# Which engine forms the input terms of a selective scan: nine states scaled by ScalarE and two multiplied by VectorE, in a new order, with data loaded ahead

## The chip, the cores and the metric

The kernel runs on one core of one Trainium2 chip. The metric is the device time of the whole program in microseconds (us); the median of repeated runs is compared. All times of an engine below are counted from the start of the profiled execution's span.

## The reference, cut to what matters

The program is four layers in a row: a selective scan (Mamba), a top-2 mixture of experts, an attention layer and a second mixture of experts. The change touches the first layer alone. Its core, with 4 sequences of 1024 steps, 512 channels d and 16 states n:

```python
xz = hidden_states @ in_proj_w
x, z = jnp.split(xz, 2, axis=-1)
x = silu(causal_conv4(x) + conv_b)
dt_low, Bm, Cm = jnp.split(x @ x_proj_w, [64, 80], axis=-1)
dt = softplus(dt_low @ dt_proj_w + dt_bias)
A = -jnp.exp(A_log)
# for each step t:
h = exp(dt_t[:, :, None] * A) * h + dt_t[:, :, None] * B_t[:, None, :] * u_t[:, :, None]
y_t = einsum('bdn,bn->bd', h, C_t)
# then:
y = (y + D_param * x) * silu(z)
return y @ out_proj_w
```

So each state n needs a decay exp(dt A_n), an input term ("drive") du B_n with du = dt x, a scan over time, a product with C_n, and a sum over the states, to which D x (the skip term) is added.

## The kernel before, in words

The layer has two stages, each a block with one instruction stream per engine; the engines meet by semaphores only.

**The front** (`norm_front`) goes over eight chunks of 512 tokens in a software pipeline: step q does the head of chunk q (projection, convolution, silu of x and z), the middle of chunk q-1 (B, C, dt's low rank), the tail of chunk q-2 (softplus, du). Results go to DRAM: z, x, dt, du, and B and C as rows of `bc`. Tail work on GpSimd (POOL) is dt (L658), du = dt x (L664) and, at L640, `weigh_x`: x times D, in place. SyncE (SP) issues all transfers in program order; the store of x of chunk c waits for `dx_done`. Before the front closes, SP waits for all stores of x, z and bc, and for all of dt and du but the last chunk's.

**The scan** (`mamba_scan`) runs 16 groups, batch b times channel block m (128 channels on the partitions, 1024 steps along the free dimension). A group has 16 states, s = 0 to 15; unit u counts them through. Per unit:

- ScalarE (ACT): `decay`, exp(dt a), 128x1024, into one of seven ring buffers (L1238).
- The drive, made in one of four ways, into a pair of PSUM banks, pairs alternating with s: **by VectorE**: TensorE broadcasts B (L1041), VectorE multiplies by du (`times_b`, L1319); **by ScalarE**: eight 128x128 tiles of the turned du are each scaled by a column of B (`scale`, L1227), then TensorE turns them back (L1015); **by diagonals**: TensorE multiplies the turned du by eight diagonal matrices of B, loaded from DRAM (L1025); **by GpSimd**: du times a broadcast B (L1445).
- VectorE (DVE): the scan (L1334). GpSimd: times C (L1458). TensorE (PE): eight transposes that sum into PSUM (L1063, `sum_states`).

Each engine's order is written out. TensorE, in its loop for s, first makes the drive of state s+1 (waiting until state s-1 is scanned), then at s = 13 and 14 turns the next group's du in two halves (L1006), at s = 4 and 5 turns the previous group's gated y back in two halves (L1076), does a part of the previous batch's output projection (L1093), and last sums state s-3; ahead of state 0's sum stands the skip term (`skip_term`, L1052), which waits for the gate of the group before. ScalarE, at s, does the decay, then the scaling for the ScalarE state after s, then at s = 5 and 6 the copy of the turned y (`copy_back`, L1250), at s = 13 and 14 the copy of the next group's turned du (`take_du`, L1215). VectorE does the gate (y times silu z, L1344) ahead of scan 3. The lines that set ScalarE's order:

```python
if s in ACT_S[:-1]:
    scale(b, m, by_act(s) + 1, first)
if back_half(m, s - 1) is not None and not first:
    copy_back(*((b, m - 1) if m else (b - 1, MT - 1)), back_half(m, s - 1), TB)
...
if s in (TURN, TURN + 1):
    take_du(nb, nm, s - TURN)
if s == max(TURN + 1, ACT_S[-1]):
    scale(nb, nm, 0, False)
```

Early in the scan's first group SP loads twelve rows of C and three of the four sets of diagonals; four rows of C, one set of diagonals and the first dt and du were loaded in the front's last two steps (`FirstGroup`). X holds the layer's input; in the scan its parts serve as buffers.

Of the kernel before, what the change touches and what calls it, by code (L numbers as in the profile page):

```python
# [14 lines left out]
P = 128  # L15
# [74 lines left out]
SCAN_POOL, SCAN_ACT, SCAN_DIAG = (4,), (1, 3, 5, 7, 9, 11, 13, 15), (2, 6, 10, 12)  # L90
# [10 lines left out]
EARLY_C = 4  # L101


class FirstGroup:


    def __init__(self, n):
        self.kept = n.sb("kept", [P, EARLY_C + 2, SEQ])
        self.c_in = [n.sem(f"c_in{i}") for i in range(EARLY_C)]
        self.b_in, self.diag_in = n.sem("b_in0"), n.sem("diag_in0")  # L110
# [12 lines left out]
def norm_front(nc, g, load_from, bc_parts, dram, weights, for_scan, early):  # L123
    with ExitStack() as ctx:  # L124
# [3 lines left out]
        rows_of, a_neg, d_par, _, scan_loads = for_scan  # L128
# [40 lines left out]
        dx_done = n.sem("dx_done")  # L169
# [31 lines left out]
        def _(sp):  # L201
# [28 lines left out]

            for q in STEPS:
                if q == HB + 2:
# [5 lines left out]
                if q == NCH:  # L238
                    sp.wait_ge(in_psum, 2 * MT * NCH)
                    sp.wait_ge(t_psum, 2 * NCH)  # L240
                    sp.wait_ge(diag_set, 16 * len(SCAN_DIAG))
# [4 lines left out]
                    for s in range(2):  # L246
                        load_c(s)
                    sp.dma_start(early.kept[:, EARLY_C, :], dram["diag"][0, 0:P * SEQ].rearrange("(p t) -> p t", t=SEQ)
                                 ).then_inc(early.diag_in, 16)
# [5 lines left out]
                if tail(q):  # L255
                    c = q - 2
                    if c < NCH - 1:
# [4 lines left out]
                        sp.wait_ge(dx_done, MT * (c + 1))  # L262
                        sp.dma_start(chunk_of("x", c), xc[:, c % XS, :, :]).then_inc(out_x[c % XS], 16)
                    else:
# [5 lines left out]
                        sp.wait_ge(dx_done, MT * (c + 1))  # L270
                        sp.dma_start(chunk_of("x", c), xc[:, c % XS, :, :]).then_inc(out_x[c % XS], 16)
# [115 lines left out]
        def _(act):  # L387
# [17 lines left out]
            def silu_conv(q, m):  # L405
                act.wait_ge(conv_step, NTAP * (MT * q + m + 1))
                if m == 0 and q >= XS:
                    act.wait_ge(out_x[q % XS], 16 * (q // XS))
                act.activation(xc[:, q % XS, m, :], conv[:, m, :], ACT.Silu).then_inc(silu_x, 1)
# [218 lines left out]
        def _(pool):  # L628
# [10 lines left out]
            def weigh_x(c, m):  # L639
                pool.tensor_scalar(xc[:, c % XS, m, :], xc[:, c % XS, m, :], d_par[:, m:m + 1], None, ALU.mult).then_inc(dx_done, 1)  # L640

            normalise(1)
            scan_loads.wait(pool)
            for q in STEPS:
# [5 lines left out]
                if c == NCH - 1:  # L650
                    for m in range(MT):
                        pool.wait_ge(last_du, m + 1)
                        weigh_x(c, m)
# [11 lines left out]
                for m in range(MT):  # L665
                    pool.wait_ge(du_done, MT * c + m + 1)
                    weigh_x(c, m)
# [42 lines left out]
def mamba_scan(nc, g, load_from, bc_parts, dram, weights, early, odd_rows, xn_rows, x_rows):  # L710
    with ExitStack() as ctx:
        n = Names(nc, ctx, "scan")
        PS, X, ident = g["PS"], g["X"], g["ident"]
        _, a_neg, _, w_out, _ = weights
# [8 lines left out]
        c_all = n.sb("c_all", [P, NST - EARLY_C, SEQ])  # L723
# [2843 lines left out]
```

## Time and profile before

| what | value |
|---|---|
| median of 3 runs | 2468.07 us (2466.24 to 2468.62) |
| the profiled execution's own time | 2466.96 us |
| its span, first to last instruction | 2465.2 us |
| VectorE busy over the span | 1707.5 us (69%) |
| ScalarE busy | 1330.7 us (54%) |
| GpSimd busy | 1382.8 us (56%) |
| TensorE matmuls busy | 2140.0 us (87%) |

Busy time is the union of an engine's instructions; consecutive instructions overlap a little, so the distance of two starts is less than a duration. Matmul ends are modelled. The shares are averages over stages with different limits; the scan, which the change is about, lies between 249 and 932 us.

### The profile page before, as it was taken

The page shows a single profiled execution, that of the slowest core. Times are in us where ns is not written, and L with a number is a line of the kernel's source. Part 1 is how long each engine was busy: PE and PEld are TensorE (multiplying, and loading weights), DVE is VectorE, ACT ScalarE, POOL GpSimd, SP SyncE. Part 2 cuts the span into 40 slices and gives each one's busy share as a digit, 9 for nine tenths or more (in the row PEclk, how much of TensorE's full clock was granted, in tenths as well). Part 3 has the DMA queues.
Part 4 walks back from the last instruction along what each step waited for, and adds up shares of the span by engine and source line. Part 5 has one row for each costly group of instructions (what it writes and reads, how often), then busy time and mean ns, then how long its engine had stood idle before and what let it go on. Part 6 is the DMA issues. An engine that isn't in the chain of part 4 may idle for free. (4 is left out here: it accounts for less than half of the span.)

```text
span 2465.2 us, 39071 instructions
## 1 busy us (share of the span) xinstructions
PE 2140.0 (87%) x13374; PEld 1482.7 (60%) x13375; DVE 1707.5 (69%) x2616; ACT 1330.7 (54%) x2582; POOL 1382.8 (56%) x1056
## 2 busy tenths in 40 slices
PE   8893787988888895899967699999998379999998
PEld 3341677878887884799964334433435246666666
DVE  7997899999999997555557889998994741111100
ACT  5675899888888884322224456666665111111110
POOL 1776899989999992577746223333334023333333
PEclk9997999999999998899987799999999689999999
DMA  5447546127216226544446623334312513333322
GB/s 171 139 173 274 190 132 231 65 65 240 62 68 222 69 78 208 123 72 71 72 89 139 144 44 70 71 83 83 71 48 68 187 44 72 69 73 74 70 52 26
DMA packets 203218, 265.00 MB, mean 107 GB/s; under 512 B 50530, under 2 KB 148642, under 8 KB 202915
## 3 DMA queue, kind: packets, MB, share of 16 engines
q1 hardware_dynamic: 173778, 223.81, 30.3%
q0 software_dynamic: 29280, 39.11, 9.9%
q8 instruction: 94, 1.54, 0.3%
q14 instruction: 66, 0.53, 0.1%
HBM read 176.87 MB, written 92.74 MB: 109 GB/s over the span
## 5 line engine op out<-in xcount | busy, mean ns | idle before, releaser
L1334 DVE TENSOR_TENSOR_SCAN scan_ring<-scan_ring,banks 128x1024 f32<-128x1024 f32 x240 | 539.1, 2275 | 22.7 <-PE banks L1025 5.6
L1458 POOL TENSOR_TENSOR scan_ring<-scan_ring,scan_c_all 128x1024 f32<-128x1024 f32 x192 | 449.1, 2374 | 30.8 <-DVE scan_ring L1334 30.5
L2588 ACT ACTIVATE attn_pt<-banks 128x1024 f32<-128x1024 f32 (+3 forms) x384 | 290.8, 810 | 170.0 <-PE banks L2536 168.2
L2479 POOL TENSOR_SCALAR_AFFINE_SELECT attn_pt<-attn_pt 128x256 f32<-128x256 f32 x256 | 102.7, 407 | 330.4 <-ACT attn_pt L2588 327.6
L1063 PE MATMUL banks<-all_ident,scan_ring 128*128 128x128 f32 x2048 | 266.0, 273 | 0.0
L3375 POOL DMA_INDIRECT out<-ffn_y,ffn_ids x64 | 105.3, 1646 | 268.4 <-DVE ffn_y L3324 257.3
L3324 DVE TENSOR_TENSOR ffn_y<-banks,ffn_gates 128x512 f32<-128x512 f32 x31 | 21.5, 692 | 328.0 <-PE banks L3063 321.3
L2610 DVE TENSOR_REDUCE attn_m_lo<-banks 128x1 f32<-128x512 f32 (+3 forms) x368 | 225.0, 654 | 28.3 <-PE banks L2501 22.0
L1063 PEld LDWEIGHTS banks<-all_ident,scan_ring 128*128 128x128 f32 x2048 | 234.9, 141 | 10.2
L2501 PE MATMUL banks<-attn_K,attn_Q 96*128 96x512 bf16 (+3 forms) x768 | 232.4, 340 | 7.0 <-DVE attn_mask L2600 5.9
L3047 PE MATMUL banks<-ffn_xgT,ffn_w 128*128 128x512 f32 x512 | 229.1, 599 | 0.8 <-ACT ffn_xgT L3116 0.8
L3063 PE MATMUL banks<-ffn_w,ffn_hT 128*128 128x256 f32 x1024 | 228.6, 380 | 0.0
L3063 PEld LDWEIGHTS banks<-ffn_w,ffn_hT 128*128 128x128 f32 x1024 | 191.9, 190 | 28.5 <-issue 4.3
L2536 PE MATMUL banks<-attn_Q,attn_K 99*128 99x512 bf16 (+3 forms) x768 | 183.3, 327 | 1.4 <-ACT attn_pt L2588 1.2
L3123 ACT ACTIVATE ffn_hT<-banks 128x1024 f32<-128x1024 f32 x64 | 65.5, 1024 | 210.6 <-PE banks L3047 210.6
L2501 PEld LDWEIGHTS banks<-attn_K,attn_Q 96*128 96x128 bf16 x768 | 73.0, 98 | 162.2 <-DVE attn_m_lo L2610 68.5
L1458 POOL TENSOR_TENSOR scan_ring<-scan_ring,mamba_kept 128x1024 f32<-128x1024 f32 x64 | 150.1, 2370 | 32.4 <-DVE scan_ring L1334 32.4
L2552 PE MATMUL banks<-attn_pt,attn_v_all 128*32 128x512 f32 (+3 forms) x1536 | 163.6, 498 | 0.8 <-POOL attn_pt L2479 0.6
L3047 PEld LDWEIGHTS banks<-ffn_xgT,ffn_w 128*128 128x128 f32 x512 | 96.1, 191 | 107.6 <-issue 106.9
L1227 ACT ACTIVATE scan_scaled<-mamba_duT,mamba_bT 128x128 f32<-128x128 f32 x512 | 156.0, 391 | 0.0
L1227 ACT ACTIVATE all_X<-mamba_duT,mamba_bT 128x128 f32<-128x128 f32 x512 | 155.9, 391 | 0.0
L1238 ACT ACTIVATE scan_ring<-mamba_dt,mamba_a_neg 128x1024 f32<-128x1024 f32 x120 | 132.8, 1139 | 18.0 <-PEq L124 18.0
(372 smaller groups left out, 4278.2 us busy)
## 6 DMA issues: line engine op xcount, KB each, us to landing
scan_c_all<-scratch_bc SPq DMA_DIRECT2D x48, 512.0 KB, 13.5
ffn_w<-in_e_w SPq DMA_DIRECT2D x16, 1024.0 KB, 5.5
attn_Q<-scratch_q SPq DMA_DIRECT2D x96, 128.0 KB, 4.1
mamba_kept<-scratch_bc SPq DMA_DIRECT2D x20, 512.0 KB, 8.0
scratch_z<-front_zs SPq DMA_DIRECT2D x8, 1024.0 KB, 6.5
scratch_x<-front_xc SPq DMA_DIRECT2D x8, 1024.0 KB, 4.3
scan_xc<-scratch_x SPq DMA_DIRECT2D x16, 512.0 KB, 5.0
scan_zs<-scratch_z SPq DMA_DIRECT2D x16, 512.0 KB, 4.0
```

The lines of the kernel that those rows point to most:

```text
L1063: mm = pe.matmul(PS[:, YB + t // 4, t % 4 * P:(t % 4 + 1) * P], ring[:, u % RING, t * P:(t + 1) * P], ident[:, :], is_transpose=True, star ...
L1227: op = act.activation(scaled_of(k)[:, t, :], duT[:, t, :], ACT.Copy, scale=bT[:, t, i:i + 1])
L1238: act.activation(to, dt[m % 2][:, :], ACT.Exp, scale=a_neg[:, m, s:s + 1]).then_inc(decayed, 1)
L1334: dve.tensor_tensor_scan(own, decay, drive, 0.0, ALU.mult, ALU.add).then_inc(scanned, 1)
L1458: pool.tensor_tensor(own, own, c_of(s), ALU.mult).then_inc(weighed, 1)
L2501: mm = pe.matmul(PS[:, k % NSB, at:at + width], Q[0:KR, kv, j0 + z, tile * P:(tile + 1) * P], K[0:KR, kv, k0:k0 + width], start=True, stop ...
L2536: mm = pe.matmul(PS[:, ST + 2 * pair + z, 0:BANK - lo], K[:, kv, kb * P:(kb + 1) * P], Q[:, kv, 2 * pair + z, h * BANK + lo:(h + 1) * BANK ...
L2552: mm = pe.matmul(PS[j * VW:(j + 1) * VW, OB, lo:BANK], v_all[:, b * KB + kb, kv, :], pt[:, (NSTEP * w + x) % 4, j, 0:BANK - lo], start=kb ...
L2588: act.activation(pt[:, at % 4, 2 * pair:2 * pair + 2, 0:width], PS[:, ST + 2 * pair:ST + 2 * pair + 2, 0:width], ACT.Exp, scale=HD ** -0.5 ...
L2610: dve.tensor_reduce(dst, PS[:, k % NSB, 0:nj * width].rearrange("p (j x) -> p j x", j=nj), AX, ALU.max).then_inc(piece_read, 1)
L3047: mm = pe.matmul(PS[:, HB + (hp % 2) * 2 + i, :], w1[:, s, k, (2 * hp + i) * P:(2 * hp + i + 1) * P], xgT[:, pr, k, :], start=k == 0, stop ...
L3063: mm = pe.matmul(PS[:, XB if by_half and hf else YB + z, hf * DM:(hf + 1) * DM], hT[:, pr, c, j * P:(j + 1) * P], w2[:, s, c, :], start=c ...
```

## The change

Drives by ScalarE are now states 0, 1, 3, 5, 7, 8, 10, 12, 14 (nine, with 0, 1 and 7, 8 next to each other); by diagonals 2, 6, 9, 11; by GpSimd 4; by VectorE 13 and 15 (two). Before: ScalarE 1, 3, 5, 7, 9, 11, 13, 15; diagonals 2, 6, 10, 12; GpSimd 4; VectorE 0, 8, 14. GpSimd no longer weighs x by D in the front; x is stored as soon as its silu is done, and TensorE's skip term multiplies by a diagonal matrix of D (`d_diag`, made by GpSimd at the scan's start) instead of the identity. C of states 4 to 6 and the three other sets of diagonals are loaded in the front's steps 6 and 7, into parts of X; the seven units meant are those of C 0 to 6. The normalised rows at the end of the scan that lay in those buffers go to other ones, and the reload of X waits for seven weighted units of the last group.

```diff
-SCAN_POOL, SCAN_ACT, SCAN_DIAG = (4,), (1, 3, 5, 7, 9, 11, 13, 15), (2, 6, 10, 12)
+SCAN_POOL, SCAN_ACT, SCAN_DIAG = (4,), (0, 1, 3, 5, 7, 8, 10, 12, 14), (2, 6, 9, 11)
-EARLY_C = 4
+EARLY_C, IN_X = 4, 3
...
             for q in STEPS:
+                if q == NCH - 2:
+                    sp.wait_ge(norm_pool, TC * (NCH - 1))
+                    sp.wait_ge(diag_set, 16 * len(SCAN_DIAG))
+                    for i in range(1, len(SCAN_DIAG)):
+                        sp.dma_start(in_x(i - 1), dram["diag"][i, 0:P * SEQ].rearrange("(p t) -> p t", t=SEQ)
+                                     ).then_inc(early.diag_in[i], 16)
+                if q == NCH - 1:
+                    for i in range(IN_X):
+                        s = EARLY_C + i
+                        sp.dma_start(in_x(4 + i), dram["bc"][NST + s:NST + s + 1, 0:SEQ].to_broadcast([P, SEQ])
+                                     ).then_inc(early.c_in[s], 16)
...
-                        sp.wait_ge(dx_done, MT * (c + 1))
-                        sp.dma_start(chunk_of("x", c), xc[:, c % XS, :, :]).then_inc(out_x[c % XS], 16)
...
                 if head(q):
+                    sp.wait_ge(silu_x, MT * (q + 1))
+                    sp.dma_start(chunk_of("x", q), xc[:, q % XS, :, :]).then_inc(out_x[q % XS], 16)
                     sp.wait_ge(z_done, MT * (q + 1))
...
-                for m in range(MT):
-                    pool.wait_ge(du_done, MT * c + m + 1)
-                    weigh_x(c, m)
...
             def reload_x():
                 for i in range(2):
                     sp.wait_ge(pair_out[i], 16 * LAST // 4)
+                sp.wait_ge(weighed, unit(BATCH - 1, MT - 1, EARLY_C + IN_X))
...
-            for s in range(EARLY_C, NST):
-                if s + 1 in SCAN_DIAG:
-                    load_diag(0, by_diag(s + 1))
+            for s in range(EARLY_C + IN_X, NST):
                 load_c(0, s)
...
             def turn_scaled(b, m, s, u):
-                pe.wait_ge(scanned, u - 1)
+                if u > 1:
+                    pe.wait_ge(scanned, u - 1)
...
             def skip_term(b, m):
-                if G:
+                if G == 0:
+                    pe.wait_ge(d_made, MT)
+                else:
                     pe.wait_ge(gated, HALVES * G)
                 pe.wait_ge(x_in, 16 * (G + 1))
                 for t in range(TPB):
-                    mm = pe.matmul(PS[:, YB + t // 4, t % 4 * P:(t % 4 + 1) * P], xc[:, t * P:(t + 1) * P], ident[:, :],
-                                   is_transpose=True, start=t % 4 == 0, stop=False, skip_group_check=True)
+                    mm = pe.matmul(PS[:, YB + t // 4, t % 4 * P:(t % 4 + 1) * P], xc[:, t * P:(t + 1) * P], d_diag[:, m, :],
+                                   start=t % 4 == 0, stop=False, skip_group_check=True)
...
+            for m in range(MT):
+                pool.tensor_scalar(d_diag[:, m, :], ident[:, :], d_par[:, m:m + 1], None, ALU.mult).then_inc(d_made, 1)
             groups(pool, group)
```

## Rows read from the trace of the kernel before

**Rows 1.** busy time of each engine in one group's stretch (us, count), TensorE clock, DMA

```profile
635.00:678.00 43.00, 38.05 (x312) 35.38 (x311) 41.80 (x23) 38.52 (x85) 40.12 (x18) 1.00 0.22 58
```

**Rows 2.** waits of the scan: who waited for whom, total, times, longest

```profile
ACT mamba_duT L1215 <- PE banks L1006: 37.6, 30, 2.9
ACT scan_yz_kept L1250 <- PE banks L1076: 29.6, 22, 2.3
```

**Rows 3.** VectorE's timeline of the scan: start, duration, line, operation

```profile
299.83 1.22 DVE L1344 TENSOR_TENSOR scan_zs<-banks,scan_zs 128x1024 f32<-128x1024 f32 x1 [0.32 <-PE banks L1063]
...
424.34 1.23 DVE L1344 TENSOR_TENSOR scan_zs<-banks,scan_zs 128x1024 f32<-128x1024 f32 x1 [0.32 <-PE banks L1063]
...
898.25 1.22 DVE L1344 TENSOR_TENSOR scan_zs<-banks,scan_zs 128x1024 f32<-128x1024 f32 x1 [1.19 <-PE banks L1063]
...
927.75 4.46 DVE L1334 TENSOR_TENSOR_SCAN scan_ring<-scan_ring,banks 128x1024 f32<-128x1024 f32 x2
```

**Rows 4.** the same timeline, inside one group

```profile
624.36 1.21 DVE L1319 TENSOR_TENSOR banks<-mamba_du,banks 128x1024 f32<-128x1024 f32 x1
625.67 2.29 DVE L1334 TENSOR_TENSOR_SCAN scan_ring<-scan_ring,banks 128x1024 f32<-128x1024 f32 x1
...
638.80 1.22 DVE L1344 TENSOR_TENSOR scan_zs<-banks,scan_zs 128x1024 f32<-128x1024 f32 x1
639.94 2.28 DVE L1334 TENSOR_TENSOR_SCAN scan_ring<-scan_ring,banks 128x1024 f32<-128x1024 f32 x1
642.13 2.26 DVE L1334 TENSOR_TENSOR_SCAN scan_ring<-banks,scan_ring 128x1024 f32<-128x1024 f32 x1
```

**Rows 5.** ScalarE's timeline of the same group

```profile
626.45 0.60 ACT L1215 ACTIVATE mamba_duT<-banks 128x512 f32<-128x512 f32 x1 [1.33 <-PE banks L1006]
626.95 1.14 ACT L1238 ACTIVATE scan_ring<-mamba_dt,mamba_a_neg 128x1024 f32<-128x1024 f32 x1
627.99 2.43 ACT L1227 ACTIVATE scan_scaled<-mamba_duT,mamba_bT 128x128 f32<-128x128 f32 x8
630.33 2.18 ACT L1238 ACTIVATE scan_ring<-scan_dt,mamba_a_neg 128x1024 f32<-128x1024 f32 x2
...
647.04 0.60 ACT L1250 ACTIVATE scan_yz_kept<-banks 128x512 f32<-128x512 f32 x1 [1.57 <-PE banks L1076]
```

**Rows 6.** TensorE's matmuls of the same group

```profile
628.01 0.60 PE L1041 MATMUL banks<-mamba_bc_parts,mamba_pick 96*128 96x512 bf16 x2 [0.72 <-DVE scan_ring L1334]
...
640.08 1.09 PE L1052 MATMUL banks<-all_ident,scan_xc 128*128 128x128 f32 x8 [0.51 <-DVE scan_zs L1344]
...
644.54 2.02 PE L1025 MATMUL banks<-all_X,mamba_duT 128*128 128x128 f32 x16
646.40 0.60 PE L1076 MATMUL banks<-all_ident,scan_zs 128*128 128x128 f32 x4
```

**Rows 7.** SyncE's transfers between the two stages

```profile
236.71 0.36 SPq L271 DMA_DIRECT2D scratch_x<-front_xc  x1
248.91 0.34 SPq L898 DMA_DIRECT2D scan_c_all<-scratch_bc  x1
```

**Rows 8.** transfers from 236 to 249 us: size, us to landing

```profile
scratch_x<-front_xc SPq DMA_DIRECT2D x1, 1024.0 KB, 11.6
```

**Rows 9.** VectorE's timeline in the front's last steps

```profile
185.76 1.22 DVE L556 TENSOR_SCALAR front_w<-front_u 128x2048 f32<-128x2048 f32 x1
...
205.44 1.60 DVE L556 TENSOR_SCALAR front_w<-front_u 128x2048 f32<-128x2048 f32 x1
...
234.73 0.46 DVE L625 TENSOR_SCALAR mamba_a_neg<-mamba_a_neg 128x64 f32<-128x64 f32 x1
```

**Rows 10.** GpSimd's timeline there

```profile
200.34 7.17 POOL L640 TENSOR_SCALAR front_xc<-front_xc,mamba_d_par 128x512 f32<-128x512 f32 x4
```

**Rows 11.** VectorE's timeline, the first group's state 14

```profile
286.97 4.46 DVE L1334 TENSOR_TENSOR_SCAN scan_ring<-scan_ring,banks 128x1024 f32<-128x1024 f32 x2
```

More of the change, by code:

```diff
@@ L109, in __init__ @@
         self.c_in = [n.sem(f"c_in{i}") for i in range(EARLY_C)]
-        self.b_in, self.diag_in = n.sem("b_in0"), n.sem("diag_in0")
+        self.b_in, self.diag_in = n.sem("b_in0"), [n.sem(f"diag_in{i}") for i in range(len(SCAN_DIAG))]
+        self.c_in += [n.sem(f"c_in{i}") for i in range(EARLY_C, EARLY_C + IN_X)]
         self.out_dt, self.out_du = n.sem("out_dt"), n.sem("out_du")
@@ L168, in norm_front @@
         last_dt, last_du = n.sem("last_dt"), n.sem("last_du")
-        dx_done = n.sem("dx_done")
         block = ctx.enter_context(nc.Block())
@@ L229, in load_c, with in_x @@
                              ).then_inc(early.c_in[s], 16)
+            def in_x(slot):
+                return X[:, 4 * slot:4 * slot + 4, :].rearrange("p a c -> p (a c)")
             for q in STEPS:
+                if q == NCH - 2:
[9 more added lines that the diff above has]
+                                     ).then_inc(early.c_in[s], 16)
                 if q == HB + 2:
@@ L248, in _ @@
                     sp.dma_start(early.kept[:, EARLY_C, :], dram["diag"][0, 0:P * SEQ].rearrange("(p t) -> p t", t=SEQ)
-                                 ).then_inc(early.diag_in, 16)
+                                 ).then_inc(early.diag_in[0], 16)
                 if q == NCH + 1:
@@ L664, in _ @@
                     pool.tensor_tensor(du[:, m, :], lw[:, m, :], xc[:, c % XS, m, :], ALU.mult).then_inc(du_done, 1)
-                for m in range(MT):
-                    pool.wait_ge(du_done, MT * c + m + 1)
-                    weigh_x(c, m)
 def scan_weights(n, g):
@@ L713, in mamba_scan @@
         PS, X, ident = g["PS"], g["X"], g["ident"]
-        _, a_neg, _, w_out, _ = weights
+        _, a_neg, d_par, w_out, _ = weights
         POOL_S, ACT_S = SCAN_POOL, SCAN_ACT
@@ L722, in mamba_scan @@
         xc, zs = n.sb("xc", [P, SEQ]), n.sb("zs", [P, TPB, P])
-        c_all = n.sb("c_all", [P, NST - EARLY_C, SEQ])
+        d_diag = n.sb("d_diag", [P, MT, P])
+        c_all = n.sb("c_all", [P, NST - EARLY_C - IN_X, SEQ])
         ring = n.sb("ring", [P, RING, SEQ])
@@ L728, in mamba_scan @@
         dt_in = [early.dt_in, n.sem("dt_in1")]
-        x_in, z_in, x_used = n.sem("x_in"), n.sem("z_in"), n.sem("x_used")
+        x_in, z_in, d_made, x_used = n.sem("x_in"), n.sem("z_in"), n.sem("d_made"), n.sem("x_used")
         b_psum = n.sem("b_psum")
-        c_in = early.c_in + [n.sem(f"c_in{i}") for i in range(EARLY_C, NST)]
+        c_in = early.c_in + [n.sem(f"c_in{i}") for i in range(EARLY_C + IN_X, NST)]
         b_in = [early.b_in]
         decayed, scanned, weighed, summed = (n.sem(x) for x in ("decayed", "scanned", "weighed", "summed"))
-        diag_in = [early.diag_in] + [n.sem(f"diag_in{i}") for i in range(1, NG)]
+        diag_in = early.diag_in
         diag_set, diag_bu = n.sem("diag_set"), n.sem("diag_bu")
@@ L766, in c_of, with rows_slot @@
         def c_of(s):
-            return early.kept[:, s, :] if s < EARLY_C else c_all[:, s - EARLY_C, :]
+            if s < EARLY_C:
+                return early.kept[:, s, :]
+            if s < EARLY_C + IN_X:
+                k = 4 * (4 + s - EARLY_C)
+                return X[:, k:k + 4, :].rearrange("p a c -> p (a c)")
+            return c_all[:, s - EARLY_C - IN_X, :]
+        def rows_slot(q):
+            return yz_kept[:, 0, q - EARLY_C, :] if EARLY_C <= q < EARLY_C + IN_X else c_of(q)
         def in_x(slot):
@@ L784, in xn_of @@
         def xn_of(t):
-            return c_of(t // 4)[:, (t % 4) * DM:(t % 4 + 1) * DM]
+            return rows_slot(t // 4)[:, (t % 4) * DM:(t % 4 + 1) * DM]
         def xnT_of(k, chunk):
```

18 lines of the change are left out of this document (6 added, 12 removed).

## The prediction

> **What bounds the kernel now.** I read the summary of the engines first, then the stretch that the diff touches: two stages, the front (0 to 248.9 us) and the scan (248.9 to 932.2 us). Everything later is not touched and keeps its time. In the scan no engine is full: in 43.00 us, about one group of sixteen states, VectorE works 41.80, GpSimd 40.12, ScalarE 38.52 and TensorE 38.05 us [rows 1]. The reader is to see that four engines stand within 4 us of each other, so a saving on one is worth only as much as the next chain allows. ScalarE's free time is not free to use: most of it stands in front of two kinds of instruction, the copies of the turned du (L1215, 37.6 us) and of the turned y (L1250, 29.6 us), both waiting for TensorE [rows 2]. TensorE in turn waits for a scan or for the gate. These are round trips from VectorE through TensorE to ScalarE, and they stay as long as the order of the work stays.
>
> Period of a group, from the gates (L1344): first gate at 299.83, fourth at 424.34, last at 898.25, last scan over at 927.75 + 4.46 = 932.21 [rows 3]. That is 41.50 us a group in batch 0 (three) and 43.08 us after it (eleven); from the first scan instruction to the first gate it is 50.92 us, from the last gate to the end 33.96 us.
>
> **Unit prices**, all start to start. VectorE: scan 2.19 (639.94 to 642.13), its end 2.29 after its start, times_b 1.31 (624.36 to 625.67), gate 1.22 [rows 4]. ScalarE: decay 1.04 (626.95 to 627.99), the eight scalings of one state 2.34 (627.99 to 630.33), a copy from a bank 0.50 (626.45 to 626.95); a decay ends 1.14 after its start [rows 5], and I let VectorE take it 0.03 later, an estimate a little under the 0.05 that TensorE takes after a scan (625.67 + 2.29 to 628.01) [rows 4, 6]: 1.17. TensorE: eight transposes 1.09 and one diagonal drive 2.02, of which 0.16 is a modelled tail (644.54 to 646.40 is 1.86), two broadcasts 0.60, so 0.45 without the tail; from a turn back to ScalarE's copy 0.64 (646.40 to 647.04) [rows 5, 6].
>
> **The change, part by part.**
>
> *State moved from VectorE to ScalarE.* VectorE loses one times_b a group (1.31 us). ScalarE gains one set of scalings (2.34 us), TensorE loses two broadcasts and gains eight transposes (about 0.9 against 0.45). So per group ScalarE owes 16 x 1.04 + 9 x 2.34 + 4 x 0.50 = 39.7 us, VectorE 16 x 2.19 + 2 x 1.31 + 1.2 = 38.9 us, both under the present period. That alone would look like a gain. But ScalarE issues in order, so I walk one group, with zero at the end of the scan of state 13, E13:
>
> 1. TensorE's broadcast for state 15 waits for E13, then half 1 of du is turned, then ScalarE copies it: 0.05 + 0.45 + 0.64 = 1.14. (Between the half turn and the broadcast nothing else is issued.) Behind that copy in ScalarE's queue: scale(0), decay(15), decay(0), scale(1), decay(1), scale(3), decay(2). decay(2) starts at 1.14 + 0.50 + 3 x 2.34 + 3 x 1.04 = 11.78, scan 2 at 12.95. VectorE alone would be there at 9.97 (two scans, one times_b, two scans). Before, there were two sets of scalings in this stretch, and VectorE came last. Scan 15 is late in the same stretch, because scale(0) now stands ahead of decay(15).
> 2. Gate at 12.95 + 2.19 = 15.14, over at 16.36. From the gate's end to ScalarE's second copy of y it took 7.02 before (638.80 + 1.22 to 647.04) [rows 4, 5]: skip term, sum, drive, half a turn, sum, drive, half a turn. The skip term doubles (below, +0.93), TensorE's small wait for scan 3 inside the chain goes (about -0.4). So 7.5, and the copy comes at 23.9.
> 3. Behind that copy: decay(7), scale(8), decay(8), scale(10), decay(9), decay(10), scale(12), decay(11). The last starts at 23.9 + 0.50 + 4 x 1.04 + 3 x 2.34 = 35.5, scan 11 at 36.7.
> 4. Scans 11 and 12, times_b 13, scan 13: 2.19 + 2.19 + 1.31 + 2.29 = 7.98. E13 again at 44.7.
>
> So the period is 44.7 us in batch 0. Later batches add the output projection of the batch before; before, that cost 43.08 - 41.50 = 1.58 a group. Here it falls partly into TensorE's waits, and its cost lies between nothing and 1.58; I take the middle, 0.75: 45.45.
>
> *Skip term with a diagonal of D.* Eight transposes become eight plain matmuls of the same size. The nearest row is the diagonal drive, which shows 16 records for eight such matmuls and 2.02 against 1.09: +0.93 a group [rows 6]. Bounds: nothing (TensorE waits after the gate anyway; but nothing else of the chain can start) and four times a transpose set. Value 0.93, as its shape and type are those of the row. By the Trainium skill, TensorE: Matmul & The Clock Gate, Terms, transpose mode is four times as fast for FP32; the trace shows about twice. By the Trainium skill's factor this term would be about 2.8 and not 0.93, and the sum 28 us longer.
>
> *GpSimd's weighting leaves the front.* The last store of x stood at the end of the front: issued at 236.71, landing 11.6 later at 248.3, and the scan began 0.6 after it [rows 7, 8]. Now that store is issued before the z store of its own step, and the front ends with VectorE's last instruction (234.73 + 0.46) [rows 9] and the issue of the last du store, about 235.6, as the last dt and du stores are waited for inside the scan. With the same 0.6 the scan starts at 236.2: -12.7. In the steps before, VectorE's pass over w takes 1.60 where the weighting runs beside it (200.34 + 7.17) and 1.22 where it does not [rows 9, 10]. Normalising moves into the freed time in most steps, so I count only the last two steps, some 0.6 each: -1.3, between nothing and 3. Front: -14.
>
> *Six loads moved ahead.* Three diagonal and three C loads go to SP's queue in steps 6 and 7. They wait for the last normalising, which is GpSimd's work of step 5, and for the diagonal writes of step 4, so I put nothing on them. Cover: SP has until the next dt store. C 7 to 15 are issued at the scan's start and the first is needed some 20 us later, in a queue shorter by six transfers. Without that cover each would cost VectorE its lateness once, not per group.
>
> *The start of the scan.* State 0 is now a scaled state: nothing of VectorE precedes ScalarE. ScalarE alone needs 8 x 2.34 + 11 x 1.04 = 30.2 to decay(11), so E13 at 30.2 + 1.17 + 7.98 = 39.3, first gate at 54.4 (before 50.9): +3.5. (Before, E13 stood at 286.97 - 1.23, 36.8 after the start [rows 11].) The diagonals of D on GpSimd (four instructions of 128 columns) lie under ScalarE's first two sets; GpSimd has nothing to do until the first scan ends. The reload of X waits for seven weighted states of the last group; that lies under the nine that follow.
>
> **Sum.** First gate +3.5; batch 0: 3 x (44.7 - 41.5) = +9.6; later: 11 x (45.45 - 43.08) = +26.1; end: 44.7 - 15.1 + 5.7 = 35.3 against 33.96, +1.3. Scan +40.5, front -14: +26.5. On the profiled execution's 2466.96 us that is 2493.5, rounded to 2494; the median of the runs is 1.1 us above that execution.
>
> **The rivals.**
> - *ScalarE's second copy of y does not pin it* (the turn back comes early enough). Then ScalarE runs on from decay(2): 33.84 to decay(11), period 43.0, later 43.75. Sum 3.5 + 4.5 + 7.4 - 14 = +1.4: 2468. For it: the wait is only 1.57 us [rows 5]. Against: the gate itself comes later.
> - *The other side: VectorE stays the bound.* If decay(2) is out by E13 + 8.8 and not 11.8, each group saves its 1.31: -21 - 14, 2432. For it: ScalarE has 4.5 us free of 43 [rows 1]. Against: that time lies ahead of copies, not among the scalings. It decides at three sets of scalings against two between the du copy and scan 2.
> - *The skip term costs four transpose sets*, about 3.7 instead of 1.86: 15 x 1.85 more, 2522. The diagonal drive's row speaks against it [rows 6]. The factor that the Trainium skill, TensorE: Matmul & The Clock Gate, Terms, gives is this case.
> - *The front does not end early*: the close of the front still waits for the last stores. They are 2 MB shorter in queue; I take 5 for 14: 2503.
>
> **How the numbers follow.** Forecast 0.58, front not early 0.12, no pin 0.12, VectorE the bound 0.10, dear skip term 0.08. About 0.2% (5 us) is what a measurement can tell. Faster is the VectorE case, 0.10; same is most of the no-pin case, 0.10; slower the rest, 0.80. The range 2465 to 2511 leaves out the VectorE case and the dear skip term; the forecast's own range is 2484 to 2506, from the bounds of the projection (11 x 0.75 either way) and of the front.
>
> **What would show it.** Right: gates 44.5 to 46 us apart; VectorE idle several us a group, released by ScalarE's decay at scans 15, 2 and 11; ScalarE waiting for L1076's successor as long as before; scan starting near 236; skip term at 2.0. Wrong: VectorE without idle time, gates 42 us apart or less, or a scan start near 244.

## The result, and the profile after

| | median | runs | ratio to the kernel before |
|---|---|---|---|
| before | 2468.35 us | 4 (2466.24 to 2468.91) | |
| changed | 2508.57 us | 4 (2503.30 to 2513.02) | 1.0164 [1.0143, 1.0184] |

The changed kernel is slower by 1.6%: 40 us at the medians. Its profiled execution took 2503.30 us, its span 2501.6 us, so the traces show 36.4 us of the 40. The two traces divide as follows (the later layers are counted from the first instruction that routes tokens, 967.58 us before and 999.55 us after).

| stretch, us | before | forecast | after |
|---|---|---|---|
| start of the scan (ScalarE's first decay) | 248.92 | -14 | 227.84, -21.1 |
| scan's start to first gate | 50.9 | +3.5 | 55.8, +4.9 |
| batch 0, three groups | 124.5 | +9.6 | 136.7, +12.2 |
| later, eleven groups | 473.9 | +26.1 | 506.4, +32.5 |
| last gate to the scan's end | 34.0 | +1.3 | 36.4, +2.4 |
| scan's end to routing | 35.4 | 0 | 36.4, +1.0 |
| the rest, unchanged code | 1497.6 | 0 | 1502.1, +4.4 |
| sum | 2465.2 | +26.5 | 2501.6, +36.4 |

Lines have moved: the scan is L1347, the gate L1357, decay L1251, scaling L1240, the copy of du L1228, the copy of y L1263, turning scaled du L1026, the diagonal drive L1036, the skip term L1065, the sum L1076.

**A group of the scan.** The first fence is VectorE's timeline of the changed kernel between two gates of batch 0, answering to [rows 3, 4]; each row is start, duration, line, operation and, in brackets, the idle time before it with what ended it.

```profile
283.64 1.22 DVE L1357 TENSOR_TENSOR scan_zs<-banks,scan_zs 128x1024 f32<-128x1024 f32 x1 [0.32 <-PE banks L1076]
...
297.34 2.29 DVE L1347 TENSOR_TENSOR_SCAN scan_ring<-scan_ring,banks 128x1024 f32<-128x1024 f32 x1 [0.95 <-ACT scan_ring L1251]
300.71 9.03 DVE L1347 TENSOR_TENSOR_SCAN scan_ring<-scan_ring,banks 128x1024 f32<-128x1024 f32 x4 [1.08 <-ACT scan_ring L1251]
309.65 1.21 DVE L1332 TENSOR_TENSOR banks<-scan_du,banks 128x1024 f32<-128x1024 f32 x1
310.96 4.46 DVE L1347 TENSOR_TENSOR_SCAN scan_ring<-scan_ring,banks 128x1024 f32<-128x1024 f32 x2
315.34 1.21 DVE L1332 TENSOR_TENSOR banks<-scan_du,banks 128x1024 f32<-128x1024 f32 x1
318.54 6.71 DVE L1347 TENSOR_TENSOR_SCAN scan_ring<-scan_ring,banks 128x1024 f32<-128x1024 f32 x3 [1.99 <-ACT scan_ring L1251]
326.34 2.29 DVE L1347 TENSOR_TENSOR_SCAN scan_ring<-scan_ring,banks 128x1024 f32<-128x1024 f32 x1 [1.09 <-ACT scan_ring L1251]
328.54 1.20 DVE L1357 TENSOR_TENSOR scan_zs<-banks,scan_zs 128x1024 f32<-128x1024 f32 x1
```

The second is ScalarE's timeline of the same stretch, from the second copy of y and from the second copy of du on, answering to [rows 5].

```profile
292.29 0.60 ACT L1263 ACTIVATE scan_yz_kept<-banks 128x512 f32<-128x512 f32 x1 [1.47 <-PE banks L1089]
...
303.96 2.17 ACT L1251 ACTIVATE scan_ring<-scan_dt,mamba_a_neg 128x1024 f32<-128x1024 f32 x2
...
314.39 0.60 ACT L1228 ACTIVATE mamba_duT<-banks 128x512 f32<-128x512 f32 x1 [1.32 <-PE banks L1016]
315.02 2.44 ACT L1240 ACTIVATE scan_scaled<-mamba_duT,mamba_bT 128x128 f32<-128x128 f32 x8
317.37 1.14 ACT L1251 ACTIVATE scan_ring<-scan_dt,mamba_a_neg 128x1024 f32<-128x1024 f32 x1
318.42 1.13 ACT L1251 ACTIVATE scan_ring<-mamba_dt,mamba_a_neg 128x1024 f32<-128x1024 f32 x1
319.45 2.43 ACT L1240 ACTIVATE all_X<-mamba_duT,mamba_bT 128x128 f32<-128x128 f32 x8
321.79 1.14 ACT L1251 ACTIVATE scan_ring<-mamba_dt,mamba_a_neg 128x1024 f32<-128x1024 f32 x1
322.83 2.43 ACT L1240 ACTIVATE scan_scaled<-mamba_duT,mamba_bT 128x128 f32<-128x128 f32 x8
325.17 2.17 ACT L1251 ACTIVATE scan_ring<-mamba_dt,mamba_a_neg 128x1024 f32<-128x1024 f32 x2
```

The reader is to see the new queue: between the copy of du and decay 2 (325.17) stand three sets of scalings, and VectorE, done with scan 1 at 325.25, stands idle 1.09 us until scan 2. The gate waits for nothing but scan 2, so it is ScalarE's queue that sets it. Scan 15 waits 1.99 us in the same place.

The waits of the scan, added up, answer to [rows 2] (engine and line that waited, for whom, us in total, times, longest):

```profile
DVE scan_ring L1347 <- ACT scan_ring L1251: 65.1, 56, 2.0
...
ACT mamba_duT L1228 <- PE banks L1016: 44.0, 27, 2.4
...
ACT scan_yz_kept L1263 <- PE banks L1089: 28.6, 23, 2.3
```

VectorE now waits 65.1 us for decays; between 270 and 910 us alone it is 60.8, and was 3.1 before. ScalarE's own waits in front of the copies are about as large as before or larger: 44.0 us (37.6) and 28.6 us (29.6).

**The clock.** Groups of one kind come in two lengths. The first fence has the busy time by engine from gate to gate (stretch, length, busy time with count of TensorE's matmuls, its weight loads, VectorE, ScalarE and GpSimd, TensorE's granted clock, DMA share, GB/s), answering to [rows 1]. The second has two groups of the kernel before, at the same place of two batches; then come two stretches of 3 us right behind one gate of the changed kernel, and TensorE's matmuls there.

```profile
328.54:373.42 44.88, 35.55 (x300) 32.80 (x300) 39.06 (x21) 40.14 (x93) 39.73 (x18) 1.00 0.14 48
...
511.20:558.39 47.19, 41.29 (x320) 38.04 (x320) 39.81 (x21) 41.77 (x96) 41.38 (x19) 0.96 0.16 57
...
696.14:741.74 45.60, 39.69 (x320) 36.45 (x320) 39.76 (x21) 40.19 (x93) 39.78 (x18) 1.00 0.18 59
```
```profile
553.79:596.58 42.79, 36.60 (x298) 33.81 (x298) 40.81 (x22) 37.50 (x92) 38.82 (x18) 0.96 0.77 263
...
726.02:768.80 42.78, 34.96 (x298) 32.30 (x298) 40.80 (x21) 37.49 (x91) 38.83 (x18) 1.00 0.78 267
```
```profile
373.42:376.42 3.00, 1.75 (x12) 1.75 (x13) 3.00 (x3) 3.00 (x6) 3.00 (x2) 0.89 0.00 0
376.42:379.42 3.00, 3.00 (x18) 3.00 (x17) 2.57 (x2) 2.56 (x9) 3.00 (x2) 0.54 0.00 0
```
```profile
284.92 2.05 PE L1065 MATMUL banks<-scan_d_diag,scan_xc 128*128 128x128 f32 x16 [1.37 <-DVE scan_zs L1357]
...
374.67 2.84 PE L1065 MATMUL banks<-scan_d_diag,scan_xc 128*128 128x128 f32 x16 [1.92 <-DVE scan_zs L1357]
377.30 1.92 PE L1076 MATMUL banks<-all_ident,scan_ring 128*128 128x128 f32 x8
```

The stretches 511.20 and 696.14 have the same matmuls (320) and the same VectorE work; at clock 0.96 the group is 1.59 us longer. In the other fall shown, clock 0.54 means that TensorE ran nearly all of that stretch at the lower of its two levels, 1.2 instead of 2.4 GHz: the same skip term took 2.84 us instead of 2.05, the sum behind it 1.92 instead of 1.04 (the same sum behind the skip term of 284.92). TensorE had stood idle 1.92 us just before. Five of the fourteen periods have 0.96, before it was one. That one cost nothing: 42.79 us against 42.78 at clock 1.00. So a fall does not have one price. By the Trainium skill, TensorE: Matmul & The Clock Gate, Part 1, the clock is low by default and activity releases it; the trace agrees in that its clock fell behind an idle stretch, but an idle stretch of the same length stands ahead of the skip term at 329.79 (1.93 us), without a fall.

**The front.** VectorE's last front instruction, SyncE's last store of du and the scan's first load answer to [rows 7, 9]. Ahead of them stand casts of 32x512 with and without GpSimd at work beside VectorE (its rows in the third fence). The last fence has the cast of the kernel before that stands where the one at 195.70 does now; there it runs beside the weighting [rows 10].

```profile
195.70 0.41 DVE L584 CAST mamba_bc_parts<-front_xd 32x512 bf16<-32x512 f32 x1
...
205.62 1.22 DVE L584 CAST mamba_bc_parts<-front_xd 32x512 bf16<-32x512 f32 x1
...
226.45 0.19 DVE L637 TENSOR_SCALAR mamba_a_neg<-mamba_a_neg 128x64 f32<-128x64 f32 x1
```
```profile
226.56 0.47 SPq L280 DMA_DIRECT2D scratch_du<-front_du  x1
227.83 0.43 SPq L910 DMA_DIRECT2D scan_c_all<-scratch_bc  x1
```
```profile
190.67 4.97 POOL L669 TENSOR_TENSOR front_du<-front_lw,front_xc 128x512 f32<-128x512 f32 x4
204.06 5.58 POOL L663 TENSOR_TENSOR front_lw<-front_lw,front_less 128x512 f32<-128x512 f32 x4 [8.42 <-ACT front_lw L455]
```
```profile
201.34 0.83 DVE L572 CAST mamba_bc_parts<-front_xd 32x512 bf16<-32x512 f32 x1
```

GpSimd is done at 195.64 and idle until 204.06; the cast at 195.70 takes 0.41 us, the same cast at 205.62, beside a GpSimd multiplication that both kernels have, 1.22 us. Beside the weighting it took 0.83 us, and this loss is gone. The Trainium skill, SBUF — State Buffer, SBUF: two separate sides, says that VectorE and GpSimd share one pair of ports, which a GpSimd instruction, or a VectorE instruction in a two-port mode or with two SBUF inputs, holds as a lock for its whole length. The 0.81 us lost at 205.62 is less than one of GpSimd's four multiplications (5.58 / 4 = 1.40), which agrees; in which mode the cast ran, no trace shows.

### The profile page after: what moved, and what is told of

Same layout as the page of the kernel before. It is cut to its first block and busy times, and to the rows that moved or that the text cites. A ratio compares the mean times of both kernels' runs of the same rounds, so it can differ in the third digit from the quotient of the medians.

```text
span 2501.6 us, 39621 instructions
## 1 busy us (share of the span) xinstructions
PE 2179.9 (87%) x13598; PEld 1521.1 (61%) x13599; DVE 1681.7 (67%) x2599; ACT 1369.4 (55%) x2714; POOL 1332.8 (53%) x1028
## 5 line engine op out<-in xcount | busy, mean ns | idle before, releaser
L1347 DVE TENSOR_TENSOR_SCAN scan_ring<-scan_ring,banks 128x1024 f32<-128x1024 f32 x240 | 540.2, 2277 | 98.6 <-ACT scan_ring L1251 65.1
L1471 POOL TENSOR_TENSOR scan_ring<-scan_ring,scan_c_all 128x1024 f32<-128x1024 f32 x144 | 338.8, 2372 | 85.6 <-DVE scan_ring L1347 85.2
L1076 PE MATMUL banks<-all_ident,scan_ring 128*128 128x128 f32 x2048 | 269.8, 276 | 0.1
L1076 PEld LDWEIGHTS banks<-all_ident,scan_ring 128*128 128x128 f32 x2048 | 237.7, 143 | 7.9 <-POOL scan_ring L1471 0.5
L3078 PE MATMUL banks<-ffn_w,ffn_hT 128*128 128x256 f32 x1024 | 228.6, 380 | 0.0
L1240 ACT ACTIVATE all_X<-mamba_duT,mamba_bT 128x128 f32<-128x128 f32 x576 | 175.3, 388 | 0.3
L1240 ACT ACTIVATE scan_scaled<-mamba_duT,mamba_bT 128x128 f32<-128x128 f32 x576 | 175.4, 388 | 0.2
L1784 PE MATMUL banks<-ffn_xgT,ffn_w_own 128*128 128x128 f32 x1152 | 142.2, 278 | 0.0
```

Source lines behind the costliest of these rows:

```text
L1076: mm = pe.matmul(PS[:, YB + t // 4, t % 4 * P:(t % 4 + 1) * P], ring[:, u % RING, t * P:(t + 1) * P], ident[:, :], is_transpose=True, star ...
L1240: op = act.activation(scaled_of(k)[:, t, :], duT[:, t, :], ACT.Copy, scale=bT[:, t, i:i + 1])
L1347: dve.tensor_tensor_scan(own, decay, drive, 0.0, ALU.mult, ALU.add).then_inc(scanned, 1)
L1471: pool.tensor_tensor(own, own, c_of(s), ALU.mult).then_inc(weighed, 1)
L1784: mm = pe.matmul(hidden(s, c), w1_own[:, s % 2, k, c * P:(c + 1) * P], xgT[:, s % 2, k, :], start=k == 0, stop=k == KC - 1, skip_group_che ...
L3078: mm = pe.matmul(PS[:, XB if by_half and hf else YB + z, hf * DM:(hf + 1) * DM], hT[:, pr, c, j * P:(j + 1) * P], w2[:, s, c, :], start=c ...
```

## The experiments

All but one kernel are edits of the changed one. Two theories stood at the start: (T) the states cost the time, because three sets of scalings stand between the copy of du and decay 2, and the rest of the change (front, loads, skip term) gains about 14 us; (R) something else costs it: the number of ScalarE's states, the dearer skip term, or the loads. The table has the times and the stretches that the verdicts rest on; "rest" is all that follows the scan's end. The ratios are to runs of the kernel before that were taken beside each kernel, so they differ a little from the quotient of the medians.

| kernel | median us | ratio | scan's start | scan | rest |
|---|---|---|---|---|---|
| before (profiled) | | | 248.9 | 683.3 | 1533.0 |
| changed | 2508.57 | 1.0164 [1.0143, 1.0184] | 227.8 | 735.3 | 1538.5 |
| old states | 2454.23 | 0.9939 [0.9925, 0.9952] | 228.4 | 689.1 | 1535.9 |
| new states alone | 2521.42 | 1.0209 [1.0193, 1.0224] | 248.2 | 731.9 | 1545.7 |
| other order of nine | 2471.48 | 1.0004 [0.9995, 1.0014] | 228.0 | 702.9 | 1540.5 |
| scaling behind decay 15 | 2498.61 | 1.0113 [1.0097, 1.0128] | 228.6 | 729.3 | 1540.1 |
| y turned back later | 2493.74 | 1.0104 [1.0089, 1.0120] | 228.3 | 721.1 | 1537.6 |
| skip term by transposes | 2500.34 | 1.0119 [1.0104, 1.0135] | 228.3 | 732.0 | 1541.7 |
| matmuls as filler | 2501.29 | 1.0133 [1.0117, 1.0148] | 227.4 | 732.1 | 1539.5 |
| old states, late skip term | 2456.93 | 0.9952 [0.9938, 0.9965] | 228.4 | 690.6 | 1538.1 |
| old states, skip by transposes | 2449.48 | 0.9922 [0.9905, 0.9938] | 228.8 | 683.8 | 1535.5 |
| old states, y turned back later | 2451.91 | 0.9924 [0.9907, 0.9940] | 228.5 | 683.2 | 1540.9 |

**Old states** (the change without its new states).

```diff
-SCAN_POOL, SCAN_ACT, SCAN_DIAG = (4,), (0, 1, 3, 5, 7, 8, 10, 12, 14), (2, 6, 9, 11)
+SCAN_POOL, SCAN_ACT, SCAN_DIAG = (4,), (1, 3, 5, 7, 9, 11, 13, 15), (2, 6, 10, 12)
```

> The changed kernel with the old assignment of states (eight by ScalarE, three by VectorE); the front, the early loads and the skip term through D's diagonal stay. Theory (ScalarE's queue, loaded with a third set of scalings between the du copy and scan 2, sets the period): the scan goes back to about 41.5 to 43.1 us a group, at most 0.9 more where the longer skip term shows, and the front's 21 us stay: 2447 to 2460, some 50 us under the changed kernel. Rival (the skip term or the buffers in X cost the time): gates stay 45 to 46 apart and the time stays above 2490.

2454.23 us: as T has it. The front's gain stays, the periods fall to 41.65 us in batch 0, and all fourteen are at clock 1.00. The dearer skip term and the early loads are in this kernel too, so neither can be the main loss. One group of it by engine (columns as above):

```profile
278.61:320.26 41.65, 34.67 (x294) 32.28 (x294) 40.23 (x20) 37.74 (x86) 39.65 (x18) 1.00 0.64 170
```

VectorE is busy 1.17 us more than in the changed kernel's group of 44.88 us, by the multiplication that is back, and the group is 3.2 us shorter.

**New states alone** (the kernel before with the new states; waits on scans 0 and on dt moved with them).

```diff
-SCAN_POOL, SCAN_ACT, SCAN_DIAG = (4,), (1, 3, 5, 7, 9, 11, 13, 15), (2, 6, 10, 12)
+SCAN_POOL, SCAN_ACT, SCAN_DIAG = (4,), (0, 1, 3, 5, 7, 8, 10, 12, 14), (2, 6, 9, 11)
...
-                pe.wait_ge(scanned, u - 1)
+                if u > 1:
+                    pe.wait_ge(scanned, u - 1)
...
-                if s == 0:
+                if s == BY_DVE[0]:
```

> The kernel before with only the states laid out anew; front, early loads and skip term stay as they were. Theory (the states alone slow the scan, the front alone gains): scan about 44 us longer than before, front as before: 2506 to 2516. Rival (the slowing comes from the other parts): 2468 to 2475.

2521.42 us, 5 above T's range and far from the rival's. The states alone lengthen the scan by 48.6 us, where T said 44. The rest of the excess of its trace is not in the scan: what follows it, unchanged code, took 12.7 us longer than before.

**Another order of nine** (as many ScalarE and VectorE states; the pair 0, 1 is gone, and two sets stand ahead of decay 2).

```diff
-SCAN_POOL, SCAN_ACT, SCAN_DIAG = (4,), (0, 1, 3, 5, 7, 8, 10, 12, 14), (2, 6, 9, 11)
+SCAN_POOL, SCAN_ACT, SCAN_DIAG = (4,), (1, 3, 5, 7, 8, 10, 12, 13, 15), (2, 6, 9, 11)
```

> The changed kernel with the same numbers of states (nine by ScalarE, two by VectorE) in another order: ScalarE 1, 3, 5, 7, 8, 10, 12, 13, 15, VectorE 0 and 14, so that two and not three sets of scalings stand between the second du copy and scan 2. Theory (place of the scalings): by the same walk scan 2 at 11.55, the period 42.0 to 42.4 in batch 0, about 2.5 under the changed kernel's, 15 times: 2466 to 2476. Rival (a ninth set is too much wherever it stands): period still 44.5 to 46, 2500 to 2510.

2471.48 us, as T has it: the place of the scalings costs most of the time, not their number. Of the 46.2 us by which the scan of the changed kernel is longer than with the old states, 32.4 are gone and 13.8 are left. ScalarE's timeline from the second copy of du on:

```profile
308.13 0.60 ACT L1228 ACTIVATE mamba_duT<-banks 128x512 f32<-128x512 f32 x1
308.63 1.14 ACT L1251 ACTIVATE scan_ring<-scan_dt,mamba_a_neg 128x1024 f32<-128x1024 f32 x1
309.67 2.44 ACT L1240 ACTIVATE scan_scaled<-mamba_duT,mamba_bT 128x128 f32<-128x128 f32 x8
312.00 2.18 ACT L1251 ACTIVATE scan_ring<-mamba_dt,mamba_a_neg 128x1024 f32<-128x1024 f32 x2
314.08 2.43 ACT L1240 ACTIVATE all_X<-mamba_duT,mamba_bT 128x128 f32<-128x128 f32 x8
316.43 2.17 ACT L1251 ACTIVATE scan_ring<-mamba_dt,mamba_a_neg 128x1024 f32<-128x1024 f32 x2
```

Decay 2 starts 8.30 us after the copy instead of 10.78, and VectorE's scans 0 to 2 run without a gap. The period is 42.78 us, still above the 41.65 of eight states. What is left stands ahead of scans 8, 9 and 14, which wait 0.95, 1.08 and 0.52 us for decays; in the changed kernel scans 8 and 9 wait as long. In both kernels the sets of 8 and 10 stand ahead of decay 9, behind the second copy of y, where the old states have one set. That this is the cause was not tested. One kind of group, at a change of batch, is as long as in the changed kernel (46.0 to 46.9 us at clock 0.96), which T did not foresee. In the first of them scans 14 and 15 wait 2.25 and 1.37 us for decays that stand behind the copies of du, and ScalarE waits 1.00 and 2.02 us for TensorE ahead of these copies.

**Scaling behind decay 15** (the next group's first scaling moved one decay back).

```diff
-                    if s == max(TURN + 1, ACT_S[-1]):
+                    if s == NST - 1:
```

> The changed kernel with the scaling of the next group's state 0 moved behind decay 15. Theory (the work up to decay 2 counts, not its order): scan 15 is no longer late, by 1.5 to 2 us, but scan 2 is later by as much; the period stays at 44.9 to 47 and the time within 5 us of the changed kernel's 2508. Rival (decay 15 waiting behind that scaling is the loss): 1.5 to 2 us a group, 24 to 30 us faster, 2480.

2498.61 us, 5 below T's range; the rival's 24 to 30 us did not come. Scan 15's wait of 1.99 us is gone, but the wait comes back ahead of scans 0, 1 and 2 (0.53, 1.06 and 1.09 us), decay 2 starts 10.63 us after the copy instead of 10.78, and the periods of batch 0 are 44.74, 44.73 and 45.17 us. So one late scan less is worth next to nothing where the last of the queue sets the gate: at clock 1.00 the later groups are 0.15 us shorter than those of the same place in the changed kernel. The first gate came 1.2 us earlier and the third period was 1.8 us shorter; why the medians differ by 10 us is not explained by these alone.

**Y turned back later** (the turn back at states 6 and 7 instead of 4 and 5, the projection's parts moved on).

```diff
-        BACK = 4
+        BACK = 6
...
-        OUT0 = 7
+        OUT0 = 8
...
-            return (6, 8, 12, 14)[i]
+            return (9, 10, 12, 14)[i]
```

> The changed kernel with the turn back of y two units later on TensorE and ScalarE (and the output projection one unit later). Theory (the second copy of y holds ScalarE back and with it decays 7 to 11): the copy comes after scale 8 and decay 7, scan 11 about 1.2 us earlier, 15 times: about 18 us faster than the changed kernel, 2488 to 2494. Rival (ScalarE's own work sets the period, the copies only fill gaps): no change, 2498 to 2510.

2493.74 us, as expected. VectorE's waits for decays between 270 and 910 us fall from 60.8 to 44.8 us, and the mean period from 46.03 to 45.18 in the later batches. The edit moves the projection's parts as well, so that gain is not the copy's alone. But batch 0 has no projection, and there too the periods are shorter: 44.30 and 44.33 us, though at clock 0.96. So the copy of y is the second pin of the chain, as the prediction had it, but not the larger one.

**Skip term by transposes** (D left out of the result).

```diff
-                    mm = pe.matmul(PS[:, YB + t // 4, t % 4 * P:(t % 4 + 1) * P], xc[:, t * P:(t + 1) * P], d_diag[:, m, :],
-                                   start=t % 4 == 0, stop=False, skip_group_check=True)
+                    mm = pe.matmul(PS[:, YB + t // 4, t % 4 * P:(t % 4 + 1) * P], xc[:, t * P:(t + 1) * P], ident[:, :],
+                                   is_transpose=True, start=t % 4 == 0, stop=False, skip_group_check=True)
```

> The changed kernel with the skip term as eight transposes again; this leaves out the multiplication by D. Theory: the chain from the gate to ScalarE's second copy of y gets 0.4 to 0.9 us shorter and the period with it, 15 times: 6 to 14 us faster than the changed kernel, 2494 to 2502. Rival (the doubled skip term is the main cost): back to 2450 to 2470. Rival (it is hidden): no change, 2508.

2500.34 us, as expected. Groups at clock 1.00 are 44.49 and 45.17 us where the changed kernel has 44.90 and 45.60: 0.4 us a group, not the 0.93 of the instruction itself.

**Matmuls as filler** (sixteen transposes of the identity at the end of each group, which nothing reads).

```diff
+                    if s == NST - 1 and not last:
+                        pe.wait_ge(duT_made, HALVES * (b * MT + m + 2))
+                        for i in range(16):
+                            pe.transpose(PS[:, TB, i % 4 * P:(i % 4 + 1) * P], ident[:, :], ident[:, :])
```

> The changed kernel with sixteen transposes of the identity into an unused bank at the end of each group on TensorE, where it waits for scan 15. Theory of the excess over the forecast (the groups of 46.9 to 47.2 us are those in which TensorE's granted clock fell, 0.96 over the group against 1.00): with less idle time there the clock stays at 1.00, those groups come down to 45.2 to 45.6, and the time to 2494 to 2502. Rival (those groups are long for another reason): no change or slower by the added work, 2508 to 2520.

2501.29 us, as expected, though its interval and that of the changed kernel overlap. Three periods in place of five are at 0.96. The windows of its groups:

```profile
373.59:418.92 45.33, 37.70 (x324) 34.92 (x324) 39.18 (x21) 40.91 (x102) 39.80 (x18) 1.00 0.79 275
...
511.38:556.97 45.59, 41.43 (x336) 38.16 (x336) 39.76 (x21) 40.19 (x93) 39.80 (x18) 1.00 0.18 59
...
602.82:650.08 47.26, 42.49 (x334) 39.41 (x335) 39.95 (x21) 40.47 (x94) 40.09 (x18) 0.96 0.25 87
```

The group that took 47.19 us at 0.96 takes 45.59 at 1.00 with sixteen matmuls more, and the third group 45.33 instead of 46.96. VectorE's scan 8 in that third group shows where the time went, first in the changed kernel, then here (the scan is L1351):

```profile
388.74 2.29 DVE L1347 TENSOR_TENSOR_SCAN scan_ring<-scan_ring,banks 128x1024 f32<-128x1024 f32 x1 [0.94 <-ACT scan_ring L1251]
```
```profile
387.27 2.29 DVE L1351 TENSOR_TENSOR_SCAN scan_ring<-scan_ring,banks 128x1024 f32<-128x1024 f32 x1 [0.95 <-ACT scan_ring L1255]
```

From the gate to scan 8 it is 15.32 us (388.74 - 373.42) at the fall and 13.68 without it; from scan 8 to the next gate 31.64 and 31.65. So the whole 1.64 us is lost between the gate and scan 8, and the low clock lies there. Not every fall costs that: with the scaling behind decay 15, the group of 45.71 us at a change of batch is as long at clock 0.96 as at 1.00. That more work on TensorE keeps the clock up is supported only, as other groups fell here that had not.

**Old states, late skip term** (the skip term added behind the sum of state 5, off the way from gate to copy of y; edited on the old states).

```diff
-                else:
-                    pe.wait_ge(gated, HALVES * G)
...
-                                   start=t % 4 == 0, stop=False, skip_group_check=True)
+                                   start=False, stop=False, skip_group_check=True)
...
-                if s == 0:
-                    skip_term(b, m)
+                if s == 0 and b * MT + m:
+                    pe.wait_ge(gated, HALVES * (b * MT + m))
...
+                if s == SKIP_AT:
+                    skip_term(b, m)
```

> The changed kernel with the old states, and with the skip term added in the middle of the group (after the sum of state 5) where TensorE waits for VectorE, no longer between the gate and the sum of state 0. Theory: the 0.4 us a group that the old states with the new skip term lost (periods 41.65 and 43.5 against 41.24 and 43.1) come back, and perhaps as much again: 2440 to 2450. Rival (TensorE's total is what counts): as with the old states alone, 2454.

2456.93 us: missed. Batch 0 is back at 41.25 us a group, but the later groups are not shorter in the mean (43.60 against 43.51). At clock 1.00 they are up to 0.5 us shorter than with the old states alone; two are at 0.96, and 1.1 and 1.4 us longer than those of the same place there.

**Old states, skip by transposes** (the edits of "old states" and "skip term by transposes" together) **and old states, y turned back later** were run to size the skip term in the better order and to look for a faster kernel.

> The changed kernel with the old states, and the skip term formed by transposes as before (D is left out of the result), so the front, the loads and the reload are as in the change and the scan's instructions are as before. Theory: the skip term by plain matmuls costs 0.4 us a group (41.65 against 41.24 between gates) on the path in every group, so it goes away 16 times: 6.4 us off the 2454 of the old states, 2445 to 2451, periods back to 41.24 in batch 0. Rival: as with the late skip term, what batch 0 gains is lost in the later batches: 2452 to 2458.

> The changed kernel with the old states, and the turn back of y two states later on TensorE and ScalarE, with the projection's parts moved on as well, the same edit that took 15 us off the changed kernel. Theory: with the old states ScalarE's sets of scalings are spread, the second copy of y releases no run of three sets, and the edit gives little: 2450 to 2459. Rival: the copies of y hold ScalarE up in either order (29.6 us of waits before), and the edit gives 10 us or more: under 2445.

2449.48 us: T holds; the scan is 683.8 us, as before the change (683.3), so with the old states the plain matmuls cost 5.3 us of scan, 0.33 a group. And 2451.91 us with y turned back later: by the median as T has it, though in the trace the scan is 5.9 us shorter than that of the old states alone. One group of each, in this order:

```profile
320.64:361.89 41.25, 34.03 (x286) 31.33 (x286) 40.23 (x21) 37.72 (x86) 39.59 (x18) 1.00 0.15 52
```
```profile
320.05:361.29 41.24, 34.53 (x294) 32.30 (x294) 40.22 (x20) 37.73 (x86) 39.61 (x18) 1.00 0.17 57
```

Later turning hides the dearer skip term: 41.24 us with it. The old states with the rest of the change, with either time of turning back, are the fastest kernels here that compute the whole reference: 0.9924 (turned back later) and 0.9939 of the time before, their intervals overlapping.

## Why the prediction was right, and where it was not

The direction, the mechanism and the place were right: 2494 us with a range up to 2511 was forecast, 2508.57 us measured, which is above the 2484 to 2506 that the forecast gave to its own mechanism. Its failed step is the one length for all periods, and three more terms were mis-sized. The scan grew by 52.0 us where 40.5 were forecast, and the front gave 21.1 where 14 were; without the second error the time would lie past 2511, so that it lies inside the range is in part luck.

**The chain of a group: right.** With zero at the end of scan 13 (310.96 + 2.29 = 313.25) the walk put the copy of du at 1.14, decay 2 at 11.78, scan 2 at 12.95, the gate at 15.14. Measured: 1.14, 11.92, 13.09, 15.29. From the gate to the second copy of y it said 8.76 (1.22 + 7.5 and a rounding); measured 292.29 - 283.64 = 8.65. From there to decay 11 its terms add up to 11.68 (35.58, where it wrote 35.5); measured 303.96 - 292.29 = 11.67. Decay 11 ends at 305.10, just when VectorE reaches scan 11 (300.71 + 2 x 2.19 = 305.09). One detail was off: the visible idle stands ahead of scans 8 and 9, not of scan 11; the sum is the same. Forecast 44.7, measured 44.90 and 44.88. That two sets ahead of decay 2 instead of three undo most of the loss is shown by the other order of nine, and that the order of the work up to decay 2 hardly matters to the period by the scaling behind decay 15.

**The projection's 0.75: the number came out, in part by luck.** The seven later groups at clock 1.00 are 45.45 us in the mean, the forecast number. But 0.75 was the middle of a range, and the first two groups of batch 0 are 44.89 and not 44.7: by these rows the projection costs 0.56, and two errors of 0.2 cancel.

**Failed: every period at full clock.** The sum multiplied the clean period by fourteen. Five periods had a clock of 0.96. The four later ones are 47.06 us in the mean, 1.61 longer than the seven at 1.00, but two of them are groups at a change of batch, which are longer anyway. Against groups of the same place at clock 1.00 (45.60 us here; 45.33, 45.85 and 45.85 at the changes of batch with the filler) the five are 1.6, 1.6, 1.1, 1.1 and 1.6 longer: 7.0 us together, of the 11.5 by which the scan exceeded its forecast. The prediction had looked at where VectorE would stand idle, and had no term for TensorE's clock. What a fall costs in these groups is measured; why the clock fell more often with the new states stays open, as the single kernel that was run against it gives support, not proof.

**First gate +3.5 and end +1.3: a little small.** +4.9 and +2.4. In the first group too TensorE ran a slow stretch: a diagonal drive of 3.04 us at 277.88 in place of 2.02, for which scan 2 waited 1.75 us. The filler kernel's first gate stood at +3.8.

**The front's -14: too small, -21.1.** Its larger part held: with x stored early, the scan starts 1.2 us after VectorE's last instruction (forecast 1.0). The mis-sized term is GpSimd's weighting, -1.3. The prediction counted VectorE's savings in two steps and for the pass over w alone; they came in all, and VectorE ended its front at 226.64 instead of 235.19 [rows 9], 8.6 us earlier. The pass over w shows how it adds up: the first of the eight starts 0.8 us earlier than before (68.4 against 69.2), ahead of any weighting and so not by it, the last 5.8 (213.3 against 219.1). The eight passes themselves took 11.1 us before and 10.4 now; the casts and multiplications of 32x512 in the seven steps behind the first pass took 29.8 and take 23.8, and these were not counted. No kernel was run that leaves out the weighting alone.

**The skip term's +0.93: right as an instruction, too dear on the path.** It takes 2.05 us against 1.09 [rows 6], about twice. The Trainium skill, TensorE: Matmul & The Clock Gate, Terms, gives transposes in FP32 a factor of four, which is not what this trace shows. On the path it costs 0.3 to 0.4 us a group, by the two kernels with transposes.

**The rivals.** The copy of y does pin the second half: turning back later helps. VectorE is not the bound: it is idle 5.8 us of 44.88. The skip term did not cost four sets of transposes. The front did end early. The six early loads, put at nothing, cost nothing that shows: with the old states the first gate comes 50.2 us after the scan's start, before 50.9.

**Open.** The later layers, whose code is the same, took 4.4 us longer in the traces. Over the twelve traces shown the stretch behind the scan's end ranges from 1533.0 to 1545.7 us with no pattern that follows the edits, so this is taken as the spread of single executions, not shown to be. The median lies 5.3 us above the execution profiled; the spans of the other three runs are longer at a lower mean clock (2507.1, 2506.7 and 2511.3 us at 0.946, 0.945 and 0.944, against 2501.6 at 0.947), and where in them the time went was not seen.

## What to carry to other kernels

Balancing busy time between engines says little where an engine issues in order: count what stands in the queue between the instruction that is late and the one that others wait for. Moving one state from VectorE to ScalarE freed 1.3 us of VectorE a group and made the group 3.2 us longer, as its 2.3 us of scalings, with those of its neighbour, went into the one stretch that ended in the gate; in another order it was 1.1 us longer. A change of several parts is to be run in parts: this one held a gain of 21 us in the front under a loss of some 50 in the scan.

## What the runs showed of the hardware

- A fall of TensorE's clock has no fixed price: groups with the same matmuls and VectorE work took 45.6 us at a granted clock of 1.00 and 47.2 at 0.96, while before the change a group took 42.79 us at 0.96 and 42.78 at 1.00. The falls looked at came in or behind idle time of TensorE. With the old states, where VectorE hardly waits, there were none to two such groups in a trace, in the changed kernel five.
- A VectorE cast of 0.41 us took 0.83 beside GpSimd's weighting and 1.22 beside its multiplication of two tensors. With 6 to 7 us of GpSimd's work taken out of each step of the front, VectorE's small instructions got 6.0 us shorter in all and VectorE ended the front 8.6 us earlier.
